# First feed-forward stage unrolled, the wide attention's constants and layer norm made beside it, its first projections in several PSUM banks

**Profiler page.** One profiled execution on the slowest core, in us unless ns is written; L12 is line 12 of the kernel. 1 busy time (PEld: TensorE's weight loads), 2 busy tenths in 40 slices (PEclk: granted clock), 3 DMA queues, 4 the chain that ended last, 5 costly groups with the idle time before them and its releaser, 6 DMA issues. The chain is left out here.

```text
span 1907.9 us, 31821 instructions
## 1 busy us (share of the span) xinstructions
PE 1499.9 (79%) x10754; PEld 1116.1 (58%) x10754; DVE 1292.2 (68%) x4984; ACT 1028.9 (54%) x2452; POOL 658.6 (35%) x779
## 2 busy tenths in 40 slices
PE   6649999999999999978324970599999999641595
PEld 5626676776767667557214960366666666431595
DVE  6567767777676777664742536699899998574353
ACT  2317767677676767512102420499999999410241
POOL 1034555555555555510463661000000000056365
PEclk9859999999999999989556995599999999855798
DMA  8120000000000000001103532000000000101262
GB/s 184 68 73 1 1 2 1 1 1 2 1 1 1 1 1 1 1 13 35 33 26 92 108 50 51 1 1 2 1 1 1 1 1 1 45 28 55 65 122 29
DMA packets 75629, 52.83 MB, mean 28 GB/s; under 512 B 6408, under 2 KB 69642, under 8 KB 75472
## 3 DMA queue, kind: packets, MB, share of 16 engines
q1 hardware_dynamic: 59856, 40.62, 7.8%
q0 software_dynamic: 15616, 10.23, 3.9%
HBM read 28.25 MB, written 26.26 MB: 29 GB/s over the span
## 5 line engine op out<-in xcount | busy, mean ns | idle before, releaser
L539 POOL TENSOR_TENSOR a0prob<-a0prob,a0inv 128x512 f32<-128x512 f32 (+3 forms) x512 | 349.8, 720 | 331.8 <-DVE a0inv L743 331.8
L687 ACT ACTIVATE a0prob<-a0prob,a0nm 128x512 f32<-128x512 f32 (+3 forms) x512 | 281.7, 554 | 35.4 <-DVE a0nm L736 35.3
L1159 ACT ACTIVATE a1prob<-a1prob,a1nm 128x384 f32<-128x384 f32 (+3 forms) x512 | 251.5, 554 | 7.8 <-DVE a1nm L1247 6.1
L1247 DVE CUSTOM_DVE_ANT_0 a1prob<-a1ps,a1bias 128x256 f32<-128x256 f32 (+3 forms) x512 | 227.9, 485 | 31.4 <-issue 31.4
L736 DVE CUSTOM_DVE_ANT_0 a0prob<-a0ps,a0bias 128x512 f32<-128x512 f32 (+3 forms) x512 | 231.2, 482 | 1.6 <-issue 1.6
L1013 PE MATMUL a1pt<-ident,a1prob 128*128 128x128 f32 x1280 | 189.4, 282 | 20.5 <-DVE a1PT L1256 19.2
L581 PE MATMUL a0pt<-ident,a0prob 128*128 128x128 f32 x1280 | 181.6, 281 | 5.5 <-POOL a0prob L539 4.8
L1013 PEld LDWEIGHTS a1pt<-ident,a1prob 128*128 128x128 f32 x1280 | 141.9, 141 | 59.4 <-DVE a1PT L1256 35.4
L581 PEld LDWEIGHTS a0pt<-ident,a0prob 128*128 128x128 f32 x1280 | 141.6, 142 | 49.2 <-POOL a0prob L539 18.5
L1383 POOL MEMSET m2wg<- 128x128 f32 x1 | 0.2, 204 | 459.1 <-POOLq L72 459.1
L589 PE MATMUL a0pm<-a0PT,a0V 128*64 128x512 f32 (+3 forms) x1024 | 157.8, 444 | 0.0
(11 more groups left out here) (371 smaller groups left out, 3457.4 us busy)
## 6 DMA issues: line engine op xcount, KB each, us to landing
m1w<-in_W SPq DMA_DIRECT2D x24, 256.0 KB, 3.7
m2w<-in_W SPq DMA_DIRECT2D x24, 256.0 KB, 3.8
slots<-blank SPq DMA_DIRECT2D x16, 330.0 KB, 7.9
m1in<-slots SPq DMA_DIRECT2D x8, 330.0 KB, 3.7
m2in<-slots SPq DMA_DIRECT2D x8, 330.0 KB, 3.7
skew<-a0rows SPq DMA_DIRECT2D x1, 2056.0 KB, 9.6
x<-in_x SPq DMA_DIRECT2D x4, 512.0 KB, 6.1
a0bias<-skew SPq DMA_DIRECT2D x1, 2048.0 KB, 8.4
```

The lines of the kernel that those rows point to most:

```text
L539: c = nc.gpsimd.tensor_tensor(s, s, inv[n % 2][a][:, i:i + 1].broadcast_to([P, (i + 1) * P]), ALU.mult)
L687: nc.scalar.activation(s, s, ACT.Exp, bias=negmax[n % 2][a][:, i:i + 1], scale=-1.0, accum_out=total[n % 2][a][:, i:i + 1]).then_inc(exp_o ...
L1159: nc.scalar.activation(s, s, ACT.Exp, bias=negmax[n % 2][a][:, i:i + 1], scale=-1.0).then_inc(exp_ok, 1)
L1247: nc.vector.tensor_tensor_reduce(out=prob[n % 2][a][:, START[i]:START[i] + w], in0=bank[:, at:at + w], in1=bias[:, n % G4 * G4 + a, S - w: ...
```

**Timings so far.**

| what | before |
|---|---|
| median of 3 runs | 1909.03 us |
| the profiled execution's own time | 1909.6 us |
| its span | 1907.9 us |
| TensorE busy | 1499.9 us (79%) |
| VectorE busy | 1292.2 us (68%) |
| ScalarE busy | 1028.9 us (54%) |
| GpSimd busy | 658.6 us (35%) |
| skewed bias written to DRAM, issue to landing | 9.6 us |
| skewed bias read back, issue to landing | 8.4 us |
| blanking transfers, issue to landing, median of 16 | 7.9 us |

**Reference program.**

```python
# w_gate, w_up, w_down are int32, times 1/127
def ffn(x):   h = silu(x @ wg.T) * (x @ wu.T); return h @ wd.T          # 128 -> 384 -> 128
def attn(x):  # 16 heads of width 64
    bias = rel_table[clip(j - i + 16, 0, 32)]                           # relative position, per head
    s = (x @ Wq) @ (x @ Wk).T / 8 + bias, causal
    return softmax(s) @ (x @ Wv) @ Wp + bp
x = x + 0.5 * ffn(layernorm(x))
x = x + attn(layernorm(x))
x = x + 0.5 * ffn(layernorm(x))
x = x + 0.5 * moe(layernorm(x)); x = x + attn1(layernorm(x)); x = x + 0.5 * moe1(layernorm(x))
```

**Patch.** The block of loads and the attention's own preparation block go. A new function `first_ffn` loads `x` in five pieces, issues the weights from ScalarE's queue, and runs the eight groups unrolled. Beside each group it carries out pieces of the attention's preparation, and the layer norm of the attention for the groups whose result is added. That layer norm normalises on ScalarE (`Identity` with scale and bias), no longer on VectorE. The blanking transfers are issued by SyncE behind the skewed bias. `ffn0` stays for the second stage, without its branch for the first.

```diff
+        def layer_norm(ctx, tag, cuts, bank, rows, slots_of_rows):
+            def normalise(act, g):
+                act.wait_ge(r_ok, 5 * (piece(g) + 1))
+                if g >= slots_of_rows:
+                    act.wait_ge(tp_ok, g + 1 - slots_of_rows)
+                for j in range(4):
+                    t = 4 * g + j
+                    n = nc.scalar.activation(rows(g, j), x[:, t, :], ACT.Identity, bias=shift[:, t:t + 1],
+                                             scale=rstd[:, t:t + 1])
+                n.then_inc(xn_ok, 1)
...
+        def first_ffn(tag, consts):
+            CUTS1, CUTS2 = (0, 4, 8, 16, 24, 32), (0, 8, 16, 24, 32)
+            LOADS = (0, 4, 8, 16, 24, 32)
...
+                    @block.sync
+                    def _(sp):
+                        for q in range(len(LOADS) - 1):
+                            T = slice(LOADS[q], LOADS[q + 1])
+                            sp.dma_start(x[:, T, :], rows_in[:, T, :]).then_inc(loaded[q], 16)
+                        prep.load(sp)
+                        prep.skew_rows(sp)
+                        sp.wait_ge(made, 6)
+                        for buf in slots:
+                            for e in range(E):
+                                sp.dma_start(buf[e * CAP:(e + 1) * CAP, :].rearrange("(j p) c -> p j c", p=P),
+                                             blank[:]).then_inc(blanked, 16)
+                        for sums in (summed, out):
+                            sp.dma_start(sums[TOKENS:TOKENS + CAP, :].rearrange("(j p) c -> p j c", p=P),
+                                         blank[:, :, 0:C]).then_inc(blanked, 16)
...
+                        after.power(pool, 2)
+                        prep.mask(pool)
+                        added(4)
+                        added(5)
+                        after.power(pool, 3)
+                        added(6)
+                        added(7)
...
+                        for g in range(GROUPS):
+                            up(g, 0)
+                            if 1 <= g < GROUPS - 1:
+                                before.turn(pe, g + 1)
+                            up(g, 1)
+                            if g >= 4:
+                                after.turn(pe, g - 4)
+                            up(g, 2)
+                            if g > 0:
+                                down(g - 1)
+                        after.turn(pe, GROUPS - 4)
+                        down(GROUPS - 1)
+                        for g in range(GROUPS - 3, GROUPS):
+                            after.turn(pe, g)
...
+                        for g in range(GROUPS):
+                            silu(g, 0)
+                            if 1 <= g < GROUPS - 1:
+                                before.high(act, g + 1)
+                            silu(g, 1)
+                            if g >= 4:
+                                after.high(act, g - 4)
+                            silu(g, 2)
+                            if g + 2 < GROUPS:
+                                before.normalise(act, g + 2)
+                            if g < 4:
+                                prep.band(act, g)
+                            if 2 <= g < 5:
+                                prep.high(act, g - 2)
+                            if g >= 3:
+                                after.normalise(act, g - 3)
+                            if g >= 4:
+                                prep.left(act, g - 4)
...
+                def skew_rows(sp):
+                    sp.wait_ge(rows_ok, 8)
+                    sp.dma_start(skew.ap().rearrange("h p c -> p h c"), rows[:]).then_inc(sk_out, 16)
+                    sp.wait_ge(sk_out, 16)
+                    shifted = bass.AP(skew, 0, [[BAND - 1, P], [P * BAND, H], [1, BAND - 1]])
+                    sp.wait_ge(left_ok, 4)
+                    sp.dma_start(bias[:, :, S - BAND + 1:S], shifted).then_inc(sk_in, 16)
+                    sp.wait_ge(sk_in, 16)
+                    sp.wait_ge(p_in, 16)
...
+                def left(act, k):
+                    hs = slice(4 * k, 4 * k + 4)
+                    act.wait_ge(r_in, 32)
+                    nc.scalar.activation(bias[:, hs, 0:S - BAND + 1], tab[:, hs, 0:1].broadcast_to([P, 4, S - BAND + 1]),
+                                         ACT.Copy).then_inc(left_ok, 1)
+                def mask(pool):
+                    pool.wait_ge(sk_in, 16)
+                    nc.gpsimd.affine_select(out=bias[:, :, S - P:S], in_=bias[:, :, S - P:S], compare_op=ALU.is_ge,
+                                            fill=NEG, base=0, pattern=[[0, H], [-1, P]], channel_multiplier=1).then_inc(mask_ok, 1)
```

In the attention, the first query projection stays in `pm`, the first key projection goes to `po`, and the first three blocks of values go to `ps2`, `ps3` and `pt0`:

```diff
+                first_q, first_k, first_v = pm, po, (ps[2], ps[3], pt[0])
...
                         project(0, 0)
-                        pe.wait_ge(lo_ok, 1)
                         project(0, 1)
                         for g in range(3):
-                            if g == 0:
-                                pe.wait_ge(lo_ok, 2)
-                            else:
-                                pe.wait_ge(vc_ok, g)
                             values(g)
                         for n in range(STEPS + 1):
                             m, run = n - 1, n < STEPS
                             if n + 1 < STEPS:
-                                pe.wait_ge(vc_ok, units(n - 1))
+                                if n > 0:
+                                    pe.wait_ge(vc_ok, units(n - 1))
+                                else:
+                                    pe.wait_ge(lo_ok, 1)
...
                             if run:
+                                if n == 0:
+                                    pe.wait_ge(vc_ok, 2)
                                 scores(n, 2)
```

More of the change, by code:

```diff
@@ L88, in program @@
         blank = sbuf(top, "blank", [P, ST, ROW])
[L89 to L112, removed]
+        (blanked,) = sems(top, "top", "blanked")
         def norm_parts(ctx, tag, keep=None, pieces=2, loads=None):
@@ L203, in norm_parts, with piece, stats, start @@
             return parts
-        def ffn0(tag, first=False):
-            with ExitStack() as ctx:
-                ln = norm_parts(ctx, f"{tag}n", pieces=4, loads=loaded if first else None)
+        def layer_norm(ctx, tag, cuts, bank, rows, slots_of_rows):
+            st = sbuf(ctx, f"{tag}st", [P, TILES, 6])
+            mv = sbuf(ctx, f"{tag}mv", [P, TILES, 2])
+            ve, rs, t1, rstd, shift = (sbuf(ctx, f"{tag}{n}", [P, TILES]) for n in ("ve", "rs", "t1", "rstd", "shift"))
+            stat_ok, ve_ok, rs_ok, r_ok, xn_ok, tp_ok, hi_ok, lo_ok = sems(
+                ctx, tag, "stat_ok", "ve_ok", "rs_ok", "r_ok", "xn_ok", "tp_ok", "hi_ok", "lo_ok")
+            def piece(g):
+                return next(h for h in range(len(cuts) - 1) if cuts[h + 1] > 4 * g)
+            def stats(dve, first, end):
+                for t in range(first, end):
+                    nc.vector.bn_stats(st[:, t, :], x[:, t, :]).then_inc(stat_ok, 1)
+            def start(dve, h):
+                a, b = cuts[h], cuts[h + 1]
+                dve.wait_ge(stat_ok, a + b)
+                for t in range(a, b):
+                    nc.vector.bn_aggr(mv[:, t, :], st[:, t, :]).then_inc(stat_ok, 1)
+                dve.wait_ge(stat_ok, 2 * b)
+                nc.vector.tensor_scalar(ve[:, a:b], mv[:, a:b, 1], EPS, None, ALU.add).then_inc(ve_ok, 1)
+            def power(pool, h):
+                T = slice(cuts[h], cuts[h + 1])
+                pool.wait_ge(ve_ok, h + 1)
+                nc.gpsimd.tensor_tensor(rs[:, T], ve[:, T], half[:, T], ALU.pow).then_inc(rs_ok, 1)
+            def newton(dve, h):
+                T = slice(cuts[h], cuts[h + 1])
+                dve.wait_ge(rs_ok, h + 1)
+                nc.vector.tensor_tensor(t1[:, T], rs[:, T], rs[:, T], ALU.mult).then_inc(r_ok, 1)
+                dve.wait_ge(r_ok, 5 * h + 1)
+                nc.vector.tensor_tensor(t1[:, T], t1[:, T], ve[:, T], ALU.mult).then_inc(r_ok, 1)
+                dve.wait_ge(r_ok, 5 * h + 2)
+                nc.vector.tensor_scalar(t1[:, T], t1[:, T], -0.5, 1.5, ALU.mult, ALU.add).then_inc(r_ok, 1)
+                dve.wait_ge(r_ok, 5 * h + 3)
+                nc.vector.tensor_tensor(rstd[:, T], rs[:, T], t1[:, T], ALU.mult).then_inc(r_ok, 1)
+                dve.wait_ge(r_ok, 5 * h + 4)
+                nc.vector.scalar_tensor_tensor(shift[:, T], mv[:, T, 0], -1.0, rstd[:, T], ALU.mult,
+                                               ALU.mult).then_inc(r_ok, 1)
+            def normalise(act, g):
[7 more added lines that the diff above has]
+                n.then_inc(xn_ok, 1)
+            def turn(pe, g):
+                pe.wait_ge(xn_ok, g + 1)
+                before = [h for h in range(g) if bank(h) is bank(g)]
+                if before:
+                    pe.wait_ge(lo_ok, before[-1] + 1)
+                for j in range(4):
+                    t = nc.tensor.transpose(bank(g)[:, j * P:(j + 1) * P], rows(g, j), ident[:])
+                t.then_inc(tp_ok, 1)
```

(270 more changed lines are left out.)

36 lines of the change are left out of this document (19 added, 17 removed).

**Outcome.**

| | before | after |
|---|---|---|
| median | 1908.59 us (4 runs, 1906.41 to 1910.72) | 1888.41 us (4 runs, 1885.66 to 1889.18) |
| span of the profiled execution | 1907.9 us | 1886.8 us |
| end of the first stage's last down product | 78.67 us | 84.79 us |
| start of the attention's first projection | 126.58 us | 114.28 us |
| start of the next step's projection | 139.68 us | 119.59 us |

What follows compares the result with a forecast made beforehand. Bounds: TensorE in the first feed-forward loop, then the attention's preparation and first projections sharing one PSUM bank. Savings of 14 us (preparation) and 6.5 us (projections) sum to 20 us: 1889 us, 1878 to 1900 in 8 of 10 cases.

Steps and rivals of the forecast that it cites:

- The forecast of 14: Preparation under the first feed-forward loop: first projection at 80 + 9 + 21 + 2 = 112 us against 126.58, 14 us saved.
- That a block ends only when SyncE has issued: End of the first block: after four loads taking 4.04 us from 0.79, the next stage began at 5.65.
- the layer norm, the mask and the row additions would end under the blanking's issue: Attention's preparation: these, about 12 us behind the read of the skewed bias, stay under SyncE's blanking transfers.
- A start 4 us earlier, given back later: First feed-forward loop: begins some 4 us earlier, lost again to four more transpose groups and short ScalarE waits.
- nearly full in the middle groups: First feed-forward loop: ScalarE, a quarter busy before, would be nearly full in the middle groups.
- The five projections: Attention's first projections: in five banks, at TensorE's low clock, about 6.5 us instead of 13.1, another 6.5 us saved.
- The way to slower: First feed-forward loop: Identity between Silu calls reloads ScalarE's table, 1.28 us each, about 28 us; ends near 1917; slower 0.04.

**Why the prediction was right.**

The measured outcome has two causes of about the same size, and each was run without the other. The attention's preparation went under the first feed-forward stage: with that alone the kernel took 1898.05 us, 11.4 less than before. The attention's five first projections went into five PSUM banks (buffers that hold TensorE's products) and no longer wait for each other's readers: with that alone it took 1898.98 us, 10.5 less. Together they gave 20.2 us, with a forecast of 20. What the parts of the stage's rewriting are worth one by one (the earlier start, the order, ScalarE in place of VectorE for the normalising) was not run.

**The hidden preparation gave 12.3 us, not the 47.9 that stood there.** Before, 47.9 us lay between the first stage's last down product (78.67) and the first projection (126.58). After, 29.5 us still lie there (84.79 to 114.28), so 18.4 were hidden; and the stage itself ends 6.1 us later, which leaves 12.3. The forecast of 14 came from following the chain that is not hidden: last piece of the bias constants, read of the skewed bias, SyncE's eighteen issues, end of the block. Link by link:

| link | forecast | measured |
|---|---|---|
| last hidden product | near 76 us | 78.84 us |
| last piece of the bias constants | near 80 us | 82.35 us |
| read of the skewed bias | 8.4 us (9 in the sum) | 8.5 us |
| issue of eighteen blanking transfers | about 21 us | 20.55 us |
| end of the block to the first matmul | 2 us | 2.8 us |
| first projection | 112 us | 114.28 us |

The first projection came 2.3 us late, and so did the last piece of the bias constants at the head of the chain: the lateness is the loop's, and the links behind it missed by less than 1 us each. (From 126.58 to the forecast 112 are 14.6 us, taken as 14.)

**That a block ends only when SyncE has issued** was read from the first 5 us of the kernel before. It carried the forecast, and it held: with the eighteen transfers issued ahead of the skewed copy, where the loop covers them, the kernel took 1881.68 us, 6.7 less than the changed kernel, and the first projection followed the last arithmetic by 2.7 us in place of 8.6. That the layer norm, the mask and the row additions would end under the blanking's issue also held: about 12 us behind the read were forecast, 14.7 measured, and the issue went on for another 5.8. With GpSimd computing the last power before it waits for the read as well, the kernel took 1875.77 us: the first projection came 7.6 us earlier still, so half of that 14.7 us was the order of GpSimd's work.

**A start 4 us earlier, given back later,** was mis-sized. The loop's first matmul came at 14.44 against 15.96, 1.5 us earlier. The weights and rows did arrive sooner, but the tiles are now normalised on ScalarE, 1.64 us for a group of four, where VectorE took 2.14 for two groups, and the high part of the first group stands between the two groups' normalising on the same engine. Nor did the loop only give 4 us back: the last hidden product had ended at 74.11 before (the forecast put it near 76) and ends at 78.84 after, so the loop takes 64.4 us from its first matmul to there, where it took 58.2. The forecast named the right reasons, four more groups of transposes and short waits on ScalarE, and made them too small: in that stretch TensorE is busy for 59.0 us against 55.5 and idle for 5.4 against 2.7. Of its idle time 3.6 us ended with a hidden product, and VectorE, which makes them, waited 4.9 us in all for ScalarE's Silu. ScalarE was to be "nearly full in the middle groups": from 40 to 60 us it is busy 8.3 of 10 us, against 3.6 before. That the normalising on ScalarE is what it lacks time for was not tried by a run.

**The five projections** were forecast at 6.5 us for 13.1 and took 5.3, a saving of 7.8 and not of 6.5. The mechanism was right: with one bank put back in the changed kernel the five took 13.09 us, with 0.69 to 1.41 us of wait for ScalarE or VectorE ahead of each but the first. The size was off because TensorE's clock was to stay at its low level through them. It did start there, at a granted clock of 0.50 (1.2 GHz) after 10 us without a matmul, but rose to 2.4 GHz 3.9 us into the five; with the waits in place it rose only 17 us behind the first. When it rises isn't fixed: in the three other kernels with five banks it came 4.8, 5.5 and 6.1 us behind the first matmul, and the five took 5.7, 6.0 and 6.3 us, near the forecast. The Trainium skill, in "TensorE: Matmul & The Clock Gate", section "What's actually happening", says that the throttled level is the default and that activity releases it. The traces agree: without gaps the rise came at 3.9 to 6.1 us, with them at 17.

The two errors, 1.7 us too much for the preparation and 1.3 too little for the projections, nearly cancel, and that was luck; the sum was better than its terms.

**The way to slower,** a reload of ScalarE's table each time Identity stands between Silu calls, did not come. The first stage has two table loads of 1.28 us after the change, as before, the first at 2.38 us under the wait for `x`. The Trainium skill, in "ScalarE: Activation LUTs", section "Table sets: the hidden batching unit", says that cheap functions such as copy and identity are in every set; the trace agrees, with two loads beside 64 normalising calls.

**What to carry to other kernels.**

When work is moved under a busy loop, follow the longest chain of what cannot start early, through transfers and waits, to the end of the block; here 47.9 us of preparation were worth 12.3 because a bias constant written last held a read, the read held an engine's queue, that queue held the block, and the stage that covers the rest grew by 6.1 us at its end. An engine that only issues transfers takes part in the end of a block: put transfers that nobody awaits ahead of those that must wait, and on a computing engine put what doesn't need a transfer ahead of what waits for it (6.7 and 5.9 us here). At the start of a stage, before the other banks are in use, let independent products take a bank each: the waits for the readers cost their own time and kept TensorE at its low clock here.

**What the runs showed of the hardware.**

TensorE's clock fell back to its low level a second time, soon after the attention's start, in some executions and not in others. Windows of the changed kernel and of the kernel before with the banks alone, from about the same step on:

```profile
125.00:130.00 5.00, 2.82 (x10) 1.31 (x9) 1.61 (x11) 5.00 (x18) 2.16 (x4) 0.84 0.01 3
130.00:135.00 5.00, 4.36 (x21) 3.61 (x23) 3.05 (x9) 2.11 (x5) 3.30 (x6) 0.50 0.01 2
135.00:140.00 5.00, 5.00 (x39) 3.28 (x39) 3.96 (x19) 4.29 (x14) 0.86 (x1) 0.98 0.00 0
```

```profile
133.00:143.00 10.00, 7.17 (x44) 4.21 (x42) 4.87 (x24) 7.74 (x20) 1.60 (x2) 1.00 0.00 0
143.00:153.00 10.00, 8.80 (x65) 5.99 (x67) 7.75 (x31) 7.42 (x24) 6.23 (x11) 1.00 0.00 0
```

In the first the granted clock is 0.50 from 130 to 135, behind five microseconds in which TensorE was busy for 2.82; in the second it stays at 1.00, though there too TensorE was busy for only 2.19 us from 138.5 to 143.5 (and, with the projections back in one bank, for 2.81 from 135 to 140, with the clock at 1.00 to 150). The fall stands in the profiles of the kernel before, of the changed kernel and of both runs with the blanking ahead; it is missing in the two runs with one half of the change each. From the attention's first to its last transposes the four with it took 656.9 to 657.8 us and the two without it 654.6 and 655.1, so 2 to 3 us of a difference between two single executions of this kernel may be this alone. Why it comes in one and not in the other was not tried and stays open.
